# Decoder layer on eight cores: the first half of the experts' combined sums goes over ScalarE, GpSimd and SyncE, and the experts' picks move to the front of their step

## The chip, the cores and the metric

The kernel runs on the 8 cores of one Trainium2 chip. Each core computes 2 of the 16 batch rows and needs nothing from the others. The time is the device time of the slowest core, in microseconds (us), taken several times; less is better.

## The reference, cut to what matters

A decoder layer: self-attention with a relative bias, cross-attention over a context of 120 tokens, and a feed-forward layer of experts, each with its residual sum. The change touches the end of the second and the end of the third.

```python
x = x + self_attention(layernorm(x))            # 16 heads, relative bias
x = x + cross_attention(ctx, layernorm(x))      # softmax over 120 keys, then @ fc_w.T + fc_b
# experts, on layernorm(x) in groups of t = 32 tokens:
logits = einsum('bgtd,des->bgtes', grouped, controller) + tie
perm = (logits == max(logits, axis=-3))         # each expert set picks one token of the 32
dispatched = einsum('bgtd,bgtes->bgesd', grouped, perm)
inner = relu(einsum('bgesd,desf->bgesf', dispatched, f1) + bias)
intermediate = einsum('bgesf,esfd->bgesd', inner, f2)
out = einsum('bgesd,bgtes->bgtd', intermediate, perm)   # "combine"
x = x + out
```

A core holds 2 x 512 tokens of 512 numbers, all float32.

## The kernel before, in words

The program is written by hand. Three blocks follow one another (`self_attention`, `cross_attention`, `expert_ffn`); in each, every engine has its own instruction list, and the engines meet only at semaphores. Between two blocks all engines wait for each other, so a block ends with the last engine's last instruction.

**The tokens** lie in `tokens` (`x` in the code): 128 partitions, 8 tiles (`TILES`) of 128 tokens, 512 numbers each. All sums are made in place there.

**The end of `cross_attention`.** A loop over `n` runs through 32 steps and a tail of 15 (`STEPS + TAIL`). In the tail the last output tile is computed, and, beside it, batch row 0 is made ready for the experts. Step 38 (`LOGITS_AT`) on TensorE makes the controller's logits (L953, 4 matmuls into the bank `ca_ps_m`) and then the last output tile (L1012, 24 matmuls into `ca_ps_fc`). On VectorE step 39 (`PICK_AT`) holds three things, in this order: `add_output` of the last tile (L1117, needs the 24 matmuls), `statistics` of the tile before it (L1055), and `pick_tokens` (L1073 logits + tie, L1076 the greatest of each group of 32, L1078 the comparison that writes `shared_pick`). Nothing else is left in this block after them. The first thing that TensorE does in the next block is to transpose `shared_pick` (L1418).

**The start of `expert_ffn`.** ScalarE and GpSimd split the normalised tokens in a high and a low part (L1604, L1363), TensorE transposes the picks, runs 8 transposes to no purpose but to be busy (L1426), and dispatches tokens to experts (L1439); VectorE places the picks (L1542), takes statistics (L1505, L1508), copies results (L1499), and normalises batch row 1 (L1513), for which it needs `rstd`, made by GpSimd (L1368, L1370).

**The middle.** `inner_layer` (L1449) and `outer_layer` (L1464) run for 32 quads of experts; the outer layer's columns are done in three parts (`COLUMNS`: 256, 128 and 128 wide). While TensorE does parts 1 and 2, ScalarE copies each result out of PSUM (L1642), and VectorE turns part 0 and part 1 by 32x32 transposes in 16 + 8 pieces (L1579, function `turn`), into `rows` (`ff_wide`).

**The combine, at the end.** 16 visits `v`: first all 8 tiles for columns 0 to 255 (half 0), then all 8 tiles for columns 256 to 511 (half 1). A visit is 4 matmuls on TensorE, one for each group of 32 tokens (L1487; the trace has two records for each), into one of three banks `ff_ps_f`, one addition on VectorE that reads the bank and `tokens` (L1592), and one store to HBM. Half 0 needs the 16 pieces of part 0, half 1 needs all 32 pieces. The 8 pieces of the last part are turned one in each visit of half 0, ahead of that visit's addition:

```python
for v in range(HALVES * TILES):
    u = combine_at(v)
    if v < TILES:
        turn(PARTS - 1, range(v * PIECES[-1] // TILES, (v + 1) * PIECES[-1] // TILES))
    half, n = divmod(v, TILES)
    dve.wait_ge(f_full, u + 1)
    sums = x_rows[:, n, half_of(half)]
    nc.vector.tensor_tensor(sums, sums, ps_f[u % 3][:, 0:HALF], ALU.add).then_inc(f_free[u % 3], 1)
```

The addition's end frees the bank (`f_free`), and ScalarE, which does no other work by then, waits for the same semaphore and issues the store (L1649). TensorE can be three visits ahead of the additions at most. SyncE's last step waits until all 16 stores have landed.

Of the kernel before, what the change touches and what calls it, by code (L numbers as in the profile page):

```python
# [7 lines left out]
ALU = mybir.AluOpType  # L8
# [770 lines left out]
def cross_attention(nc, x, w, cross, experts):  # L779
# [11 lines left out]
    TILES = B * T  # L791
# [11 lines left out]
    PICK_AT = LOGITS_AT + 1  # L803
# [34 lines left out]
    with ExitStack() as ctx:  # L838
        sb = lambda name, shape, dt=F32: ctx.enter_context(nc.sbuf_tensor("ca_" + name, shape, dt))
        ps = lambda name: ctx.enter_context(nc.psum_tensor("ca_" + name, [P, 512], F32))  # L840
        sem = lambda name: ctx.enter_context(nc.semaphore("ca_" + name))
# [9 lines left out]
        logit, best = sb("logit", [P, L]), sb("best", [P, L // TG])  # L851
# [197 lines left out]
        @block.vector  # L1049
        def _(dve):  # L1050
            def statistics(t):

                dve.wait_ge(fc_free, t + 1)
                if t >= T:
                    nc.vector.bn_stats(experts.stats[:, t - T, :], x[:, 1, t - T, :]).then_inc(s_stats, 1)  # L1055
                    return
                nc.vector.bn_stats(stats[:, t, :], x[:, 0, t, :]).then_inc(s_stats, 1)
                if t == T - 1:
                    dve.wait_ge(s_stats, T)
                    for i in range(T):  # L1060
                        nc.vector.bn_aggr(mv[:, i, :], stats[:, i, :]).then_inc(s_mv, 1)

            def normalise(t):
                dve.wait_ge(s_rstd, 1)
                nc.vector.tensor_scalar(experts.xn[0][:, t, :], x[:, 0, t, :], mv[:, t, 0:1], rstd[:, t:t + 1],
                                        ALU.subtract, ALU.mult).then_inc(normed, 1)

            def pick_tokens():

                bank, free = filled(dve, ("el",))  # L1070
                by_group = lambda ap: ap.rearrange("p (g t) -> p g t", t=TG)
                dve.wait_ge(ctrl_loaded, 64)
                nc.vector.tensor_tensor(by_group(logit[:]), by_group(bank[:]),  # L1073
                                        tie[:].unsqueeze(1).to_broadcast([P, L // TG, TG]), ALU.add).then_inc(free, 1)
                freed(dve, use_of["el",])
                nc.vector.tensor_reduce(best[:], by_group(logit[:]), X, ALU.max).then_inc(best_ready, 1)  # L1076
                dve.wait_ge(best_ready, 1)
                nc.vector.tensor_tensor(by_group(experts.pick[:, 0:L]), by_group(logit[:]),  # L1078
                                        best[:].unsqueeze(2).to_broadcast([P, L // TG, TG]),
                                        ALU.is_equal).then_inc(picked, 1)  # L1080

            def greatest(n):

                slot = n % PROBS
                dve.wait_ge(s_full, n + 1)
                nc.vector.tensor_reduce(top[:, slot, :],
                                        ps_s[n % SCORE_BANKS][:, 0:G * S].rearrange("p (a s) -> p a s", s=S), X, ALU.max
                                        ).then_inc(top_ready, 1)
                dve.wait_ge(top_ready, n + 1)
                if n >= PROBS:  # L1090
                    dve.wait_ge(exp_done, G * (n - PROBS + 1))
                nc.vector.tensor_scalar(ntop[:, slot, :], top[:, slot, :], -SCALE, None, ALU.mult).then_inc(ntop_ready, 1)  # L1092

            def invert(n):
                dve.wait_ge(exp_done, G * (n + 1))
                if n >= PROBS:
                    dve.wait_ge(prob_ready, n - PROBS + 1)
                nc.vector.reciprocal(rtotal[:, n % PROBS, :], total[:, n % PROBS, :]).then_inc(rtotal_ready, 1)  # L1098

            def take_tokens(b, k):  # L1100
                bank, free = filled(dve, ("x", b, k))
                nc.vector.tensor_copy(xnT[b][:, k, :], bank[:]).then_inc(free, 1)

            def low_output(i):
                bank, free = filled(dve, ("w", i))
                dve.wait_ge(o_high, i + 1)
                half, u = i % 2, i // 2
                space = slice(half * BY_BANK, (half + 1) * BY_BANK)
                nc.vector.tensor_tensor(oT[:, u % 2, 1, space, :].rearrange("p r n -> p (r n)"), bank[:],  # L1109
                                        oT[:, u % 2, 0, space, :].bitcast(F32).rearrange("p r n -> p (r n)"),  # L1110
                                        ALU.subtract).then_inc(free, 1)

            def add_output(u):
                dve.wait_ge(fc_full, u + 1)
                dve.wait_ge(x_biased, u + 1)
                b, t = divmod(u, T)
                nc.vector.tensor_tensor(x[:, b, t], x[:, b, t], ps_fc[:], ALU.add).then_inc(fc_free, 1)  # L1117

            greatest(0)
            for n in range(STEPS + TAIL):  # L1120
                if n + 1 < STEPS:
                    greatest(n + 1)
                if n < STEPS:
                    invert(n)
                m = n - TURN_LAG - 1
                if 0 <= m < STEPS and on_vector(m):
                    take_probs(dve, nc.vector.tensor_copy, m)

                for use in pieces(n - 1):
                    if use[0] == "x":  # L1130
                        take_tokens(*use[1:])
                    elif use[0] == "w":
                        low_output(use[1])
                i = n - FC_AT - 1
                if 0 <= i < FC_PIECES:

                    dve.wait_ge(fc_high, i + 1)
                    some = slice(i * PAIRS // FC_PIECES, (i + 1) * PAIRS // FC_PIECES)
                    nc.vector.tensor_tensor(fc_split[:, 1, some], fc[:, some], fc_split[:, 0, some].bitcast(F32),
                                            ALU.subtract).then_inc(fc_low, 1)  # L1140
                for u, j, _ in fc_pieces(n - 1):
                    if j == FC_PIECES - 1:
                        add_output(u)
                for u, j, _ in fc_pieces(n - 2):
                    if j == FC_PIECES - 1 and u < TILES - 1:
                        statistics(u)
                if 0 <= n - NORM_AT < T:
                    normalise(n - NORM_AT)
                if n == PICK_AT:
                    pick_tokens()  # L1150

        @block.scalar
        def _(act):
# [54 lines left out]
def expert_ffn(nc, x, x_out, w, experts):  # L1208
# [9 lines left out]
    TILES = B * T  # L1218
# [31 lines left out]
    with ExitStack() as ctx:  # L1250
# [60 lines left out]
        f1_loaded, f2_loaded = ring("f1_l", QUADS - F1_AHEAD), ring("f2_l", F2_RING)  # L1311
        early_loaded = ring("early_l", len(EARLY) // 2)
        rows_ready, stored = sem("rows_r"), sem("stored")

        x_rows = x[:].rearrange("p b t d -> p (b t) d")
        out_rows = x_out.rearrange("b (t p) d -> (b t) p d", p=P)
# [3 lines left out]
        def _(sp):  # L1320
# [22 lines left out]
            for turn in range(F2_RING, len(OUTER) - len(EARLY)):  # L1343
                sp.wait_ge(d_full, outer_at(outer_of(turn - F2_RING)) + 1)
                load_f2(f2_at(outer_of(turn)), outer_of(turn))
                if turn < F2_RING + F1_FIRST:
                    load_f1(turn - F2_RING + F1_LAST)
                if 0 <= turn - F2_RING - F1_AHEAD + 1 < F1_MORE // 2:

                    first = 2 * (turn - F2_RING - F1_AHEAD + 1)  # L1350
                    for i in (first, first + 1):
                        sp.wait_ge(f_full, hidden_at(F1_FIRST + i) + 1)
                        load_f2(f1_more[:, i].rearrange("p c n -> p (c n)"), EARLY[0] + 2 * i, 2)
            sp.wait_ge(stored, 16 * HALVES * TILES)

        @block.gpsimd
        def _(pool):
# [14 lines left out]

            pool.wait_ge(m_full, logits_at(B - 1) + 1)
            nc.gpsimd.memset(inner[:], 0.0).then_inc(cleared, 1)

        @block.tensor
        def _(pe):
# [125 lines left out]
        def _(dve):  # L1503
# [81 lines left out]
            for v in range(HALVES * TILES):  # L1585
                u = combine_at(v)
                if v < TILES:
                    turn(PARTS - 1, range(v * PIECES[-1] // TILES, (v + 1) * PIECES[-1] // TILES))
                half, n = divmod(v, TILES)
                dve.wait_ge(f_full, u + 1)  # L1590
                sums = x_rows[:, n, half_of(half)]
                nc.vector.tensor_tensor(sums, sums, ps_f[u % 3][:, 0:HALF], ALU.add).then_inc(f_free[u % 3], 1)  # L1592

        @block.scalar
        def _(act):
# [41 lines left out]
            for m in range(QUADS, len(OUTER)):  # L1637
# [4 lines left out]
                nc.scalar.copy(y[part][:, :, q:q + some],  # L1642
                               ps_d[u % 3][:, 0:WIDTHS[0]].rearrange("p (q n) -> p n q", q=some)
                               ).then_inc(d_free[u % 3], 1)
            for v in range(HALVES * TILES):
                half, n = divmod(v, TILES)
                u = combine_at(v)
                act.wait_ge(f_free[u % 3], u // 3 + 1)
                act.dma_start(out_rows[n, :, half_of(half)], x_rows[:, n, half_of(half)]).then_inc(stored, 16)  # L1649
# [141 lines left out]
```

## Time and profile before

| | |
|---|---|
| median of 3 runs | 471.02 us (470.03 to 491.76) |
| the profiled execution | 473.19 us |
| its slowest core's span (core 4) | 471.3 us |
| spans of the 8 cores | 464.4 to 471.3 us |
| busy share of the span, core 4 | TensorE 92%, its weight loads 69%, VectorE 65%, ScalarE 65%, GpSimd 21% |

The span runs from a core's first to its last instruction. The profiled execution's time is 1.9 us more than its slowest span. Line numbers (L1579) are those of the kernel before. "PEclk" is the clock that TensorE was granted, as a share of full speed.

### The profile page before, as it was taken

The page shows a single profiled execution, that of the slowest core. Times are in us where ns is not written, and L with a number is a line of the kernel's source. Part 1 is how long each engine was busy: PE and PEld are TensorE (multiplying, and loading weights), DVE is VectorE, ACT ScalarE, POOL GpSimd, SP SyncE. Part 2 cuts the span into 40 slices and gives each one's busy share as a digit, 9 for nine tenths or more (in the row PEclk, how much of TensorE's full clock was granted, in tenths as well). Part 3 has the DMA queues.
Part 4 walks back from the last instruction along what each step waited for, and adds up shares of the span by engine and source line. Part 5 has one row for each costly group of instructions (what it writes and reads, how often), then busy time and mean ns, then how long its engine had stood idle before and what let it go on. Part 6 is the DMA issues. An engine that isn't in the chain of part 4 may idle for free. (4 is left out here: it accounts for less than half of the span.)

```text
span 471.3 us, 8898 instructions; the slowest of 8 cores (464.4 to 471.3 us)
## 1 busy us (share of the span) xinstructions
PE 432.5 (92%) x2980; PEld 325.9 (69%) x2980; DVE 305.9 (65%) x696; ACT 305.6 (65%) x882; POOL 98.3 (21%) x100
## 2 busy tenths in 40 slices
PE   7799999999999999997868899999896879999995
PEld 6577886858677676864354577777674646999962
DVE  4575588788888887776488555555622734444895
ACT  1444388788888888985587766666330546888750
POOL 2332100141051010102263424435200632000000
PEclk9899999999999999999988999999999799999998
DMA  7668914846758474300072750000000023869224
GB/s 201 217 145 220 203 39 108 233 98 149 161 162 181 126 165 106 74 2 1 1 226 57 258 147 33 2 2 1 1 1 0 24 88 90 246 168 238 65 79 146
DMA packets 41739, 52.63 MB, mean 112 GB/s; under 512 B 5743, under 2 KB 25327, under 8 KB 41695
## 3 DMA queue, kind: packets, MB, share of 16 engines
q1 hardware_dynamic: 39391, 49.96, 40.2%
q10 hardware_dynamic: 2304, 2.10, 1.3%
q8 instruction: 25, 0.41, 0.4%
q14 instruction: 19, 0.16, 0.1%
HBM read 33.17 MB, written 2.10 MB: 75 GB/s over the span
## 5 line engine op out<-in xcount | busy, mean ns | idle before, releaser
L688 ACT ACTIVATE sa_prob<-sa_prob,sa_top 128x512 f32<-128x512 f32 x128 | 91.8, 719 | 19.2 <-DVE sa_top L591 18.8
L591 DVE CUSTOM_DVE_ANT_0 sa_prob<-sa_ps_s,sa_bias 128x512 f32<-128x512 f32 x128 | 84.5, 686 | 17.7 <-PE sa_ps_s L384 12.6
L394 PEld LDWEIGHTS sa_ps_t<-shared_ident,sa_prob 128*128 128x128 f32 x512 | 61.8, 140 | 23.5 <-ACT sa_prob L688 8.4
L394 PE MATMUL sa_ps_t<-shared_ident,sa_prob 128*128 128x128 f32 x512 | 76.9, 274 | 0.7 <-ACT shared_y L529 0.7
L1170 ACT ACTIVATE ca_prob<-ca_ps_s,ca_ntop 128x120 f32<-128x120 f32 x128 | 44.5, 363 | 26.3 <-DVE ca_ntop L1092 25.9
L384 PE MATMUL sa_ps_s<-sa_stack 128*128 128x512 f32 x128 | 60.3, 474 | 0.6 <-DVE sa_top L591 0.6
L1012 PE MATMUL ca_ps_fc<-ca_fc_split,ca_oT 128*128 128x512 f32 x192 | 52.4, 412 | 0.0
L529 DVE COPY shared_y<-sa_ps_t 128x512 f32<-128x512 f32 x62 | 42.7, 688 | 12.8 <-PE sa_ps_t L394 12.6
L529 ACT COPY shared_y<-sa_ps_t 128x512 f32<-128x512 f32 x66 | 37.6, 577 | 14.8 <-PE sa_ps_t L394 14.0
L340 PE MATMUL sa_ps_m<-early_xT_high,sa_w_parts 128*128 128x512 f32 x128 | 41.5, 406 | 2.5 <-DVE sa_xT_low L614 2.5
L918 POOL TENSOR_TENSOR ca_prob<-ca_prob,ca_rtotal 128x480 f32<-128x480 f32 x32 | 31.6, 987 | 55.3 <-DVE ca_rtotal L1098 55.3
L1012 PEld LDWEIGHTS ca_ps_fc<-ca_fc_split,ca_oT 128*128 128x128 f32 x192 | 34.1, 189 | 9.1 <-issue 3.0
L1632 ACT ACTIVATE ff_inner<-ff_ps_f,shared_bias 32x32 f32<-32x32 f32 x128 | 35.8, 279 | 6.9 <-PE ff_ps_f L1449 5.4
L304 POOL TENSOR_TENSOR tokens<-tokens,sa_o 128x512 f32<-128x512 f32 x8 | 10.3, 1284 | 141.4 <-DVEq L608 141.4
L1109 DVE TENSOR_TENSOR ca_oT<-ca_ps_m,ca_oT 128x512 fp32r<-128x512 f32 x16 | 11.1, 692 | 40.0 <-ACT ca_oT L1182 40.0
L1571 DVE COPY shared_y<-ff_ps_d 128x256 f32<-128x256 f32 x32 | 19.1, 601 | 25.9 <-PE ff_ps_d L1464 25.9
L1464 PE MATMUL ff_ps_d<-late_f,ff_inner 128*128 128x128 f32 (+1 forms) x192 | 33.4, 311 | 0.4 <-issue 0.4
L411 PE MATMUL sa_ps_m<-shared_y,cross_xn 128*32 128x512 f32 x256 | 30.6, 598 | 1.1 <-ACT shared_y L529 1.1
L340 PEld LDWEIGHTS sa_ps_m<-early_xT_high,sa_w_parts 128*128 128x128 f32 x128 | 24.5, 196 | 6.1 <-POOL sa_w_parts L285 2.7
L984 PE MATMUL ca_ps_t<-shared_ident,ca_prob 128*120 128x128 f32 x128 | 20.7, 286 | 7.5 <-DVE ca_probT L1046 6.6
L1170 ACT ACTIVATION_READ_ACCUMULATOR ca_prob<-ca_ps_s,ca_ntop 128x1 f32 x128 | 26.5, 207 | 0.0
L1449 PEld LDWEIGHTS ff_ps_f<-ff_wide,shared_y 128*128 128x128 f32 x192 | 24.8, 192 | 2.3 <-DVE ff_wide L1499 1.2
(155 smaller groups left out, 782.9 us busy)
## 6 DMA issues: line engine op xcount, KB each, us to landing
sa_stack<-sa_split SPq DMA_DIRECT2D x128, 128.0 KB, 2.4
sa_bias<-in_skewed SPq DMA_DIRECT2D x16, 448.0 KB, 4.4
late_f<-in_f SPq DMA_DIRECT2D x48, 128.0 KB, 2.9
shared_y<-in_f SPq DMA_DIRECT2D x24, 256.0 KB, 4.1
late_f<-in_f SPq DMA_DIRECT2D x16, 256.0 KB, 5.4
ca_fc<-in_fc SPq DMA_DIRECT2D x4, 512.0 KB, 6.6
out<-tokens ACTq DMA_DIRECT2D x16, 128.0 KB, 1.8
tokens<-in_x SPq DMA_DIRECT2D x4, 256.0 KB, 3.9
```

Of the source, the lines that this page charges most:

```text
L340: mm = nc.tensor.matmul(ps_m[i % 2][:], w_parts[:, which, w_part, k, :], xT_parts[x_part][:, b, k, :], start=(k == 0 and term == 0), stop= ...
L384: nc.tensor.matmul(ps_s[n % 3][:], stack[:, hh % STACKS, 0, t * P:(t + 1) * P], stack[:, hh % STACKS, 1, :], start=True, stop=True).then_i ...
L394: tr = nc.tensor.transpose(ps_t[m % 3][:, t * P:(t + 1) * P], prob[:, h % PROBS, t, j * P:(j + 1) * P], ident[:])
L411: mm = nc.tensor.matmul(ps_m[i % 2][a * DK:(a + 1) * DK, :], v[:, b, j, f:f + DK], probT[:, (cc * G + a) % TURNED, j, :], start=(j == 0), ...
L529: copy(probT[:, h % TURNED, j, :], ps_t[m % 3][:]).then_inc(t_free[m % 3], 1)
L591: nc.vector.tensor_tensor_reduce(prob[:, hh % PROBS, t, :], ps_s[n % 3][:], bias[:, h % BIASES, off:off + L], -1.0, -LOWEST, ALU.add, ALU.min,
L688: nc.scalar.activation(tile, tile, ACT.Exp, bias=top[:, n % (2 * T):n % (2 * T) + 1], scale=-1.0, accum_out=total[:, cc, t, a:a + 1]).then ...
L918: nc.gpsimd.tensor_tensor(prob[:, n % PROBS], prob[:, n % PROBS], rtotal[:, n % PROBS].unsqueeze(2).to_broadcast([P, G, S]), ALU.mult).the ...
L1012: mm = nc.tensor.matmul(ps_fc[:], oT[:, u % 2, o_part, r, :], fc_split[:, fc_part, r, :], start=(r == 0 and i == 0), stop=(r == PAIRS - 1 ...
L1170: op = nc.scalar.activation(prob[:, slot, a, :], ps_s[n % SCORE_BANKS][:, a * S:(a + 1) * S], ACT.Exp, bias=ntop[:, slot, a:a + 1], scale= ...
L1464: mm = nc.tensor.matmul(out[:, columns], inner[:, q + i, :], f2_at(m)[:, columns], start=True, stop=True)
L1632: op = nc.scalar.activation(inner[mine, q, a * GROUPS:(a + 1) * GROUPS], ps_f[u % 3][mine, a * GROUPS:(a + 1) * GROUPS], ACT.Relu, bias=bi ...
```

## The change

1. In `cross_attention`, VectorE's `pick_tokens()` is called first in its step 39, ahead of the last `add_output` and of `statistics`, not last.
2. In `expert_ffn`, half 0 of the combine is no longer added by VectorE, which in visits 0 to 7 only turns its piece. ScalarE copies each bank to a buffer `held` (two slots of 128x256, in the place of `logit`, which is free by then), waits for its own copy and frees the bank; GpSimd adds the slot to `tokens`; SyncE issues the store. From the third copy on ScalarE waits for the addition that read the slot before. Half 1 stays as it was: VectorE adds, ScalarE issues the stores.

```diff
             for n in range(STEPS + TAIL):
+                if n == PICK_AT:
+                    pick_tokens()
                 if n + 1 < STEPS:
                     greatest(n + 1)
...
-                if n == PICK_AT:
-                    pick_tokens()
...
+        sums_copied, sums_added = sem("sums_copied"), sem("sums_added")
+        held = logit[:].rearrange("p (s n) -> p s n", s=HALVES)
...
         @block.sync
+            for n in range(TILES):
+                sp.wait_ge(sums_added, n + 1)
+                sp.dma_start(out_rows[n, :, half_of(0)], x_rows[:, n, half_of(0)]).then_inc(stored, 16)
             sp.wait_ge(stored, 16 * HALVES * TILES)
...
         @block.gpsimd
             nc.gpsimd.memset(inner[:], 0.0).then_inc(cleared, 1)
+            for n in range(TILES):
+                pool.wait_ge(sums_copied, n + 1)
+                sums = x_rows[:, n, half_of(0)]
+                nc.gpsimd.tensor_tensor(sums, sums, held[:, n % 2], ALU.add).then_inc(sums_added, 1)
...
         @block.vector
                 if v < TILES:
                     turn(PARTS - 1, range(v * PIECES[-1] // TILES, (v + 1) * PIECES[-1] // TILES))
+                    continue
                 half, n = divmod(v, TILES)
...
         @block.scalar
-            for v in range(HALVES * TILES):
+            for n in range(TILES):
+                u = combine_at(n)
+                act.wait_ge(f_full, u + 1)
+                if n >= 2:
+                    act.wait_ge(sums_added, n - 1)
+                nc.scalar.copy(held[:, n % 2], ps_f[u % 3][:, 0:HALF]).then_inc(sums_copied, 1)
+                act.wait_ge(sums_copied, n + 1)
+                act.sem_inc(f_free[u % 3], 1)
+            for v in range(TILES, HALVES * TILES):
                 half, n = divmod(v, TILES)
                 u = combine_at(v)
                 act.wait_ge(f_free[u % 3], u // 3 + 1)
```

## Rows read from the trace of the kernel before

**Rows 1.** Spans and mean granted clock of the cores

```profile
core 4: 471.3 us, clock 0.978
core 5: 464.4 us, clock 0.989
```

**Rows 2.** The chain of waits that ended last, core 4: start, duration, what

```profile
440.85 7.01 DVE ff_wide L1579 x12
...
461.65 0.63 DVE ff_wide L1579
...
462.32 5.48 PE ff_ps_f L1487 x64
...
467.83 0.42 DVE tokens L1592
```

**Rows 3.** Timeline of core 4 around the start of the experts' block

```profile
355.24 6.16 PE L1012 MATMUL ca_ps_fc<-ca_fc_split,ca_oT 128*128 128x512 f32 x24
...
361.44 0.69 DVE L1117 TENSOR_TENSOR tokens<-tokens,ca_ps_fc 128x512 f32<-128x512 f32 x1 [8.34 <-PE ca_ps_fc L1012]
362.04 0.69 DVE L1055 BATCH_NORM_STATS2 shared_stats<-tokens 128x6 f32<-128x512 f32 x1
362.65 0.68 DVE L1073 TENSOR_TENSOR ca_logit<-ca_ps_m,shared_tie 128x512 f32<-128x512 f32 x1
...
364.08 0.69 DVE L1078 TENSOR_TENSOR shared_pick<-ca_logit,ca_best 128x512 f32<-128x512 f32 x1
...
365.09 1.09 PE L1418 MATMUL ff_ps_f<-shared_ident,shared_pick 128*128 128x128 f32 x4 [3.69 <-PEq L838]
```

**Rows 4.** Timeline of core 4 at the end

```profile
456.03 0.69 DVE L1579 STREAM_TRANSPOSE ff_wide<-shared_y 128x512 f32<-128x512 f32 x1
...
462.32 5.45 PE L1487 MATMUL ff_ps_f<-ff_wide,shared_pick 128*32 128x256 f32 x64 [1.81 <-DVE ff_wide L1579]
```

**Rows 5.** Instructions of GpSimd by form: count, busy us, mean ns

```profile
L1363 POOL TENSOR_TENSOR ff_split<-shared_y,ff_split 128x512 fp32r<-128x512 f32 x8 | 10.0, 1284 | 11.7 <-ACT ff_split L1604 8.3 <-DVE shared_y L1513 3.4
...
L1368 POOL TENSOR_SCALAR ff_veps<-ff_mv 128x4 f32<-128x4 f32 x1 | 0.2, 235 | 0.0
```

**Rows 6.** ScalarE's copies of line L1642: ns min/median/max, first and last start

```profile
L1642 ACT COPY shared_y<-ff_ps_d x32: 377/389/416, 440.6 to 454.5; 128x256 f32<-128x256 f32 x32
```

**Rows 7.** Stretches of core 4: length, busy of each engine, PEclk, DMA share

```profile
361.50:365.00 3.50, 0.00 (x0) 0.00 (x0) 3.20 (x5) 0.00 (x0) 0.00 (x0) 0.78 0.00 0
365.00:370.20 5.20, 5.11 (x18) 4.60 (x19) 2.94 (x8) 2.75 (x5) 3.85 (x5) 0.50 0.18 50
...
462.30:465.60 3.30, 3.28 (x32) 1.63 (x36) 1.54 (x4) 0.00 (x0) 0.00 (x0) 0.52 0.36 122
```

**Rows 8.** The chain of core 5 at the same place

```profile
456.52 3.88 PE ff_ps_f L1487 x64
...
460.42 0.42 DVE tokens L1592
```

**Rows 9.** Timeline of core 4, first microseconds of the experts' block

```profile
365.83 2.51 POOL L1363 TENSOR_TENSOR ff_split<-shared_y,ff_split 128x512 fp32r<-128x512 f32 x2 [0.68 <-ACT ff_split L1604]
...
366.82 0.68 DVE L1505 BATCH_NORM_STATS2 shared_stats<-tokens 128x6 f32<-128x512 f32 x1
...
371.07 1.91 DVE L1513 TENSOR_SCALAR shared_y<-tokens,ff_mv,ff_rstd 128x512 f32<-128x512 f32 x4
```

**Rows 10.** The same of core 6

```profile
361.61 0.63 PE L1418 MATMUL ff_ps_f<-shared_ident,shared_pick 128*128 128x128 f32 x4 [3.69 <-PEq L838]
...
366.23 1.00 DVE L1513 TENSOR_SCALAR shared_y<-tokens,ff_mv,ff_rstd 128x512 f32<-128x512 f32 x2 [0.18 <-POOL ff_rstd L1370]
```

**Rows 11.** Timeline of GpSimd in the cross-attention, core 4

```profile
244.04 2.30 POOL L924 TENSOR_TENSOR tokens<-tokens,ca_fcb 128x512 f32<-128x512 f32 x1
...
256.65 1.26 POOL L924 TENSOR_TENSOR tokens<-tokens,ca_fcb 128x512 f32<-128x512 f32 x1
```

**Rows 12.** Timeline of VectorE there

```profile
244.00 1.23 DVE L1139 TENSOR_TENSOR ca_fc_split<-ca_fc,ca_fc_split 128x1024 fp32r<-128x1024 f32 x1 [0.41 <-ACT ca_fc_split L1197]
```

## The prediction

> **What bounds the kernel now.** I read the spans first, then the chain of waits of the slowest core from its end backwards, then the timelines at the two places that the change touches. The slowest core is core 4 with 471.3 us, the fastest has 464.4 [rows 1]; the profiled execution took 473.19, so 1.9 lies around the span. It is 2.2 above the median of the runs shown (471.02), and what I work out on it I subtract from the median.
>
> At the end, the chain is VectorE from 440.85 on: it turns pieces at 7.01 / 12 = 0.584 us each, then has a piece and an addition in each visit of half 0, until the last piece ends at 461.65 + 0.63 = 462.28; then TensorE's 64 records of half 1 (5.48 us), then one addition [rows 2]. TensorE stood idle for 1.81 us before half 1, and what it waited for was the piece, not the additions [rows 4]. So in half 0 VectorE is the bound, and each addition that sits between two pieces is on the path.
>
> At the border of the blocks, TensorE's last work of the cross-attention ends at 355.24 + 6.16 = 361.40, and it starts again at 365.09, 3.69 us later. In between only VectorE works: the last sum (361.44), the statistics (362.04), and the three instructions of the picks (362.65 to 364.08 + 0.69 = 364.77), the last of the block [rows 3]. The logits that the picks need were ready at about 355.3, since on TensorE their matmuls stand ahead of the 24 that start at 355.24.
>
> **The picks, moved ahead.** No work is added or taken away. They can start at about 355.3 on a VectorE that has idled since its last sum (the idle time before 361.44 is 8.34 us) and are done by 355.3 + 2.1 = 357.5, four microseconds before the last sum can start. What was queued behind them is only that sum and the statistics, and neither is held up. The cover is thus TensorE's 6.16 us; without it they would cost their 2.12 us again. VectorE's last instruction is then the statistics, at 362.04 + 0.69 = 362.73, and with the 0.32 that lay between 364.77 and TensorE's start at 365.09 it starts at 363.05. The other engines are done earlier. **Gain: 2.04 us**, and everything behind moves with it, as nothing there waits for a transfer issued before the border.
>
> **Half 0 without additions on VectorE.** Removed: 8 additions. The last 7 pieces take 462.28 - 456.03 = 6.25 us with them, 0.89 each [rows 4], against 0.584 for a piece alone. The first of the 8 starts at about 455.13: 24 pieces at 0.584 from 440.85 end at 454.87, and ScalarE's last copy of L1642, for which it waits too, at 454.5 + 0.39 [rows 6], with 0.2 for the waits. Then 8 pieces at 0.584 to 0.62 end between 459.8 and 460.1, and I take 459.95. **Gain: 2.3 us**, if TensorE can start half 1 then.
>
> Added, in time of the kernel before. ScalarE: a copy of 128x256 from PSUM is 0.39 us, and its queue is free from 454.95 on. GpSimd: an addition of 128x256. The trace has none; the nearest is 128x512 with two inputs in SBUF, 1.284 us, and a 128x4 instruction shows 0.235 of fixed time [rows 5]. Halved it is 0.64, with the fixed part kept (1.284 + 0.235) / 2 = 0.76; the bounds are 0.64 and, if width did not count at all, 1.28. I take 0.7, as width has mattered in every pair of rows of that engine. SyncE: 8 store issues, in nobody's way, its loads of weights being issued long before.
>
> The new chain runs copy, addition, and the copy two tiles later. The first copy runs from 455.15 to 455.55; for GpSimd's reaction I allow 0.2, an estimate a little under the 0.32 of the border, and it adds from 455.75 on, one each 0.75. Copy n waits for addition n-2, so copy 7 ends at 455.75 + 5 x 0.75 + 0.7 + 0.5 = 460.7. TensorE is at most three visits ahead of the copies: visit 8, the first of half 1, needs the bank of copy 5 (459.2), and visit 10 that of copy 7. With half 1 starting at 460.0, visit 10 comes at 461.0 to 461.4. Thus the additions fit, with 0.3 to 0.7 to spare; they would start to bite at 0.8 to 0.88 us for one. The last addition ends near 461.7, its store lands long before the last store of half 1. What is late next is half 1 itself: TensorE, then VectorE's additions, then the stores.
>
> **TensorE's clock.** On core 4 it was granted 0.78 of full speed in the idle stretch at the border and 0.50 until 370.2; at the end it was 1.00 until 462.3, then 0.52 until 465.6 [rows 7]. These are the levels of 1.2 and 2.4 GHz. Before each fall TensorE had been idle (3.69 us; and 1.81 us, after a stretch in which it worked about half of the time, waiting for VectorE's additions). On core 5, whose clock was full there, half 1 took 3.88 and not 5.48 us [rows 8]. Of these 1.60 us about 0.5 come back behind it: the time from the last addition's end to the span's end is 471.3 - (467.83 + 0.42) = 3.05 on core 4 and 464.4 - (460.42 + 0.42) = 3.56 on core 5, where eight stores are squeezed into a shorter time. Net 1.1. At the border, core 4 needs 371.07 - 365.09 = 5.98 us from TensorE's start to the normalisation [rows 9]; core 6, whose four transposes took 0.63 and not 1.09 us, as the full clock was granted, 366.23 - 361.61 = 4.62, where it waits for GpSimd's rstd, which no clock changes [rows 10]. So at most 1.36.
> With the change the idle time at the border falls to 1.65 us, and at the end to about 1.1 us with visits spaced at 0.7 and not at 0.92. Both make a fall less likely, neither excludes one, and the slowest of 8 cores counts. From the bounds 0 and 2.46 I take the middle: **1.2 us**.
>
> **Sum:** 2.04 + 2.3 + 1.2 = 5.5 us. 471.0 - 5.5 = **465.5**. With no gain from the clock 466.7, with all of it 464.2.
>
> **The rivals.**
> *Neither the clock nor anything else helps:* both edits give what they show and TensorE falls to 1.2 GHz in the same places: 466.7.
> *GpSimd becomes the bound.* If an addition takes 1.28 and not 0.7, copy 7 ends at 455.75 + 5 x 1.33 + 1.28 + 0.5 = 464.2, visits 10 to 15 take 6 x 0.685 after that, and half 1 ends at 468.3, where it ended at 467.8: the second edit costs 0.5, the first still gives 2.0, total 469.5. For it: a GpSimd instruction's time is rough. Against it: 128x4 costs a fifth of 128x512.
> *VectorE and GpSimd shut each other out (slower).* The trace has one such case: the addition L924 took 2.30 us where it started beside VectorE's 128x1024 subtraction, and 1.26 elsewhere [rows 11, 12]. That subtraction reads two operands in SBUF. If the 8 pieces and the 8 additions took turns, the pieces would end at 459.95 + 8 x 0.7 = 465.5, half 1 would start 3.2 us later than now, and with the picks' 2.0 the total is 1.2 above: 472.2. It decides from 0.55 us of blocking for each addition on (2.04 + 2.3 given back). Against it: a piece reads one operand in SBUF, and so does the statistics instruction L1505, which took 0.68 in the midst of a GpSimd subtraction [rows 9], as its fellow L1055 did beside an idle GpSimd (0.69) [rows 3].
> The Trainium skill (SBUF — State Buffer, section Who interferes with whom) has the same division: a VectorE instruction with two SBUF inputs, or one in a two-port mode, holds an exclusive lock against GpSimd, and one with a single SBUF input in the ordinary mode does not. By that rule a piece is safe as long as it runs in the ordinary mode, and the trace agrees as far as 512 elements in 0.584 us go, one in 1.14 ns; in a two-port mode the rule would give this rival's 472.2.
> *The picks give nothing,* since something else held the block open: 467.6 with half of the clock's gain, 468.7 without. Against it: no other engine has work after 361.4.
>
> **How the numbers follow.** Forecast with part of the clock's gain, from 464.2 to 466.5: 0.52. No gain from the clock: 0.22. GpSimd the bound, wholly or partly (467 to 469.5): 0.1. Picks without effect: 0.05. Shut out (472.2): 0.05. The rest 0.06, half of it below 464 (the fall of the clock was dearer on other cores than on these two). The range is 463.8 to 469.5, from a little below the full gain of the clock up to the bound of GpSimd. A difference of 2% (9.4 us) is about the smallest that a measurement of this kernel tells from no change; faster by that needs less than 461.6, for which no row gives a reason (0.03), and slower needs over 480.4, twice what the worst rival costs (0.02).
>
> **What would show each step.** Right: the picks' instructions at about 6 us before the last L1117, and TensorE's idle time at the border near 1.65 us; in half 0, pieces back to back every 0.6 us, and half 1 starting some 4.9 us after the first of them and not 7.2; GpSimd's 8 additions at 0.64 to 0.76; TensorE going through half 1 without a pause at the third visit. Wrong: pieces longer than 0.7 us while GpSimd adds (shut out); a wait of TensorE for ScalarE's copy, and of that for GpSimd, ahead of visit 10 (GpSimd the bound); PEclk 0.5 at the same two places (no gain from the clock). The prediction fails above all if the clock falls at a new place, or if the slowest core of other executions is made slow before 355 us, which the change doesn't touch.

## The result and the profile after

The changed kernel takes 464.04 us (median of 10 runs, 463.45 to 485.87), the kernel before 470.74 in the same session. The ratio is 0.9866, with a 95% interval of 0.9852 to 0.9879: 6.3 us faster (5.7 to 7.0). The forecast was 465.5. Ratios here and below leave out executions in which one die ran at a lower clock, and microseconds beside them are worked out on 470.2, the median of what is left of the kernel before.

The spans of the changed kernel lie close together: the fastest and the slowest core.

```profile
core 4: 459.9 us, clock 0.992
core 5: 461.8 us, clock 0.991
```

Core 4, the slowest before, is now the fastest [rows 1]; which core is last differs between executions. All rows of after are of core 5. Its line numbers in the experts' block are 11 or 12 higher than those of the kernel before (L1487 is L1498). In the rows PE is TensorE, PEld its weight loads, DVE VectorE, ACT ScalarE, POOL GpSimd and SP SyncE; a q behind a name is that engine's queue. A timeline row has the start, the busy time and the instruction, and in brackets the engine's idle time before it and what ended that.

The border of the blocks, timeline, to be read beside [rows 3]:

```profile
352.45 6.16 PE L1012 MATMUL ca_ps_fc<-ca_fc_split,ca_oT 128*128 128x512 f32 x24
353.05 0.69 DVE L1073 TENSOR_TENSOR ca_logit<-ca_ps_m,shared_tie 128x512 f32<-128x512 f32 x1 [2.75 <-PE ca_ps_m L953]
...
354.49 0.69 DVE L1078 TENSOR_TENSOR shared_pick<-ca_logit,ca_best 128x512 f32<-128x512 f32 x1
358.64 0.69 DVE L1117 TENSOR_TENSOR tokens<-tokens,ca_ps_fc 128x512 f32<-128x512 f32 x1 [3.46 <-PE ca_ps_fc L1012]
359.25 0.69 DVE L1055 BATCH_NORM_STATS2 shared_stats<-tokens 128x6 f32<-128x512 f32 x1
...
360.26 0.63 PE L1429 MATMUL ff_ps_f<-shared_ident,shared_pick 128*128 128x128 f32 x4 [1.65 <-PEq L838]
...
364.87 1.92 DVE L1524 TENSOR_SCALAR shared_y<-tokens,ff_mv,ff_rstd 128x512 f32<-128x512 f32 x4 [0.16 <-POOL ff_rstd L1376]
```

The picks are done at 355.18, 3.46 us before the last sum can start. TensorE's idle time is 1.65 us and was 3.69: 2.04 less. Its four transposes take 0.63 and not 1.09 us, so the clock stayed full, and from its start to the normalisation it is 4.61 us and not 5.98 [rows 9]; what ends the wait there is GpSimd's rstd, as on core 6 before [rows 10].

The end, chain of waits, beside [rows 2]:

```profile
434.65 7.01 DVE ff_wide L1590 x12
...
450.11 3.65 DVE ff_wide L1590 x6
453.76 0.04 issue
453.80 3.89 PE ff_ps_f L1498 x63
457.69 0.02 issue
457.71 0.42 DVE tokens L1604
```

And the timeline at the same place, beside [rows 4]:

```profile
449.40 5.62 POOL L1385 TENSOR_TENSOR tokens<-tokens,ff_logit 128x256 f32<-128x256 f32 x8 [63.91 <-ACT ff_logit L1662]
...
453.73 0.37 ACT L1662 COPY ff_logit<-ff_ps_f 128x256 f32<-128x256 f32 x1 [0.31 <-POOL tokens L1385]
453.80 3.34 PEld L1498 LDWEIGHTS ff_ps_f<-ff_wide,shared_pick 128*32 128x32 f32 x64 [1.53 <-DVE ff_wide L1590]
453.80 3.85 PE L1498 MATMUL ff_ps_f<-ff_wide,shared_pick 128*32 128x256 f32 x64 [1.03 <-DVE ff_wide L1590]
```

The pieces run one after the other at 0.61 us each beside GpSimd's additions, of which one starts every 5.62 / 8 = 0.70 us. Half 1 is still started by the last piece, and TensorE idles 1.03 us for it and not 1.81. ScalarE's last copy ends at 454.10, before TensorE's third visit of half 1 needs its bank. Half 1 takes 3.89 and not 5.48 us.

The granted clock (the column before the last two), beside [rows 7]: the first microseconds of the experts' block, and half 1.

```profile
360.25:365.00 4.75, 4.17 (x23) 3.21 (x24) 3.66 (x10) 3.13 (x6) 3.82 (x5) 1.00 0.19 55
...
453.80:457.70 3.90, 3.85 (x64) 1.94 (x64) 2.95 (x7) 0.30 (x1) 1.23 (x2) 1.00 0.77 257
```

It was 0.50 and 0.52 before. Half 1 took 3.87 to 3.90 us on all 8 cores; before it had taken 3.88 on two and 5.14 to 5.48 on six.

### The profile page after: what moved, and what is told of

Its sections match the earlier page's. It is cut to its first block and busy times, and to the rows that moved or that the text cites. A ratio compares the mean times of both kernels' runs of the same rounds, so it can differ in the third digit from the quotient of the medians.

```text
span 461.8 us, 8920 instructions; the slowest of 8 cores (459.9 to 461.8 us)
## 1 busy us (share of the span) xinstructions
PE 426.5 (92%) x2980; PEld 321.8 (70%) x2980; DVE 303.6 (66%) x688; ACT 309.2 (67%) x890; POOL 103.8 (22%) x108
## 3 DMA queue, kind: packets, MB, share of 16 engines
q10 hardware_dynamic: 1152, 1.05, 0.7%
## 5 line engine op out<-in xcount | busy, mean ns | idle before, releaser
L340 PE MATMUL sa_ps_m<-early_xT_high,sa_w_parts 128*128 128x512 f32 x128 | 40.4, 397 | 1.0 <-DVE sa_xT_low L614 1.0
```

What stands on the lines that cost most here:

```text
L340: mm = nc.tensor.matmul(ps_m[i % 2][:], w_parts[:, which, w_part, k, :], xT_parts[x_part][:, b, k, :], start=(k == 0 and term == 0), stop= ...
```

## The experiments

**The two parts, each alone.** First the picks: `picks_only` moves the three lines of `pick_tokens()` to the front of step 39 in the kernel before, and nothing else.

> Only the picks are moved ahead; half 0 keeps its additions on VectorE. If the gain is the sum of the schedule and the clock: 2.0 us from the order and 1.2 to 1.4 from the full clock in the first microseconds of the experts' block, so 3.2 to 3.4 us below the kernel before (ratio 0.993), TensorE idle 1.65 us at the border, 4.6 us from its start to the normalisation on every core, and half 1 still at 1.2 GHz on most cores (5.1 to 5.5 us). If the clock gives nothing: 2.0 us (ratio 0.9957). If something else held the block open: no gain, and all 6.3 us come from the sums.

The same kernel was measured a second time, and the ratio is from there.

> The picks moved alone, once more, since too few runs of it could be compared: 3.3 us below the kernel before (ratio 0.993) if order and clock add up, 2.0 (0.9957) if the clock gives nothing.

Measured: ratio 0.9925 (0.9901 to 0.995), 3.5 us (2.4 to 4.7). In the first profile TensorE idles 1.65 us at the border on every core and needs 4.61 to 4.63 us to the normalisation. Its core 5, in the timeline:

```profile
359.81 0.63 PE L1418 MATMUL ff_ps_f<-shared_ident,shared_pick 128*128 128x128 f32 x4 [1.65 <-PEq L838]
...
364.44 1.00 DVE L1513 TENSOR_SCALAR shared_y<-tokens,ff_mv,ff_rstd 128x512 f32<-128x512 f32 x2 [0.18 <-POOL ff_rstd L1370]
```

and the start of half 1 on the same core, in its chain:

```profile
455.69 3.88 PE ff_ps_f L1487 x64
```

Half 1 took 5.35 to 5.47 us on three cores and 3.87 to 3.92 on five: with the visits as they were, the clock still fell on some. The expectation had most cores there, as before; why it was fewer is not shown, and a part of the 3.5 us may come from it.

From TensorE's start at the border to its start of half 1 are 455.69 - 359.81 = 95.88 us here, 462.32 - 365.09 = 97.23 before, and 453.80 - 360.26 = 93.54 in the changed kernel. Nothing between differs but the two things in question. So 1.35 us are the clock's at the border on core 4 (forecast: at most 1.36), and 2.34 the pieces' (forecast: 2.3). The other cores bear the pieces' share out: all 8 need 95.86 to 95.89 here and 93.54 to 93.59 in the changed kernel. The clock's share differs by core: before, the 8 cores needed 96.19 to 97.26 us, so it was 0.3 to 1.4. Core 6, which [rows 10] show at the full clock up to the normalisation, is no exception. It needed 97.06 us, and its clock fell a little later:

```profile
370.00:372.00 2.00, 2.00 (x7) 1.53 (x6) 0.69 (x1) 0.58 (x1) 2.00 (x3) 0.50 0.18 15
```

Then the sums: `sums_only` is the changed kernel with the picks back in their old place.

> Only half 0's additions go over ScalarE and GpSimd; the picks stay last. Schedule and clock: 2.3 us from the pieces without additions and 1.1 from half 1 at the full clock (3.88 us on every core), so 3.4 us below the kernel before (ratio 0.9928), with the border as before (3.69 us idle, 1.2 GHz behind it). If the clock gives nothing: 2.3 us (ratio 0.995). If the clock at the end was kept up by what the picks did, half 1 is at 5.1 to 5.5 us here.

Measured: ratio 0.9945 (0.9928 to 0.9961), 2.6 us (1.8 to 3.4), the forecast of 3.4 at the interval's edge. The 2.3 us without the clock lie inside it too, so the time alone doesn't settle whether the clock helped here; the profile does. Half 1 took 3.87 to 3.90 us on every core, so with the new visits the clock at the end doesn't hang on the picks; the border had 3.69 us idle on every core. The two parts add up: 3.5 + 2.6 = 6.1, against 6.3 together.

**The clock alone.** `busy_both` leaves order, waits and additions of the kernel before and gives TensorE transposes to no purpose in its two idle stretches; `busy_tail` has only the second group.

```diff
@@ cross_attention, behind TensorE's loop
+            for _ in range(24):
+                nc.tensor.transpose(ps_s[0][:, 0:P], ident[:], ident[:])
@@ expert_ffn, TensorE, combine
                 half, n = divmod(v, TILES)
+                if v == TILES:
+                    for _ in range(12):
+                        nc.tensor.transpose(ps_m[0][:, 0:P], ident[:], ident[:])
                 if n == 0:
                     pe.wait_ge(rows_ready, sum(PIECES[:1 if half == 0 else PARTS]))
```

> The kernel before, with transposes to no purpose on TensorE alone: 24 behind its last matmul of the cross-attention and 12 ahead of half 1, each group shorter than the idle time there; no order, wait or addition is changed. If the clock is a term of its own: 1.1 us at the end and 1.3 at the border, 2.4 us below the kernel before (ratio 0.995), half 1 at 3.88 us and 4.6 us to the normalisation on every core. If the full clock in the changed kernel was a side show: ratio 1.0. If the order of work alone explains the gain, also 1.0.

> The kernel before with the 12 transposes to no purpose ahead of half 1 alone. The clock's term at the end by itself: half 1 at 3.88 us on every core, 1.1 us below the kernel before (ratio 0.9977), and the border as before with 1.2 GHz behind it. If the stores bound the end: half 1 is shorter and the span is not.

Measured: 0.9954 (0.9936 to 0.9973) for both, 2.2 us (1.3 to 3.0), and 0.9972 (0.9959 to 0.9986) for the end alone, 1.3 us (0.7 to 1.9). With both, every core took 0.63 us for the four transposes and 4.62 to 4.63 to the normalisation; half 1 took 3.87 to 3.90 us on every core with both and 3.87 to 3.94 with the end alone. Core 0 with both, and with the end alone:

```profile
457.68 3.88 PE ff_ps_f L1492 x64
```

```profile
458.55 3.94 PE ff_ps_f L1490 x55
```

With both, the slowest core, 3, still lost its clock once, behind the normalisation. It needed 97.17 us from the border to half 1, where the seven others needed 95.86 to 95.90:

```profile
372.00:374.00 2.00, 2.00 (x6) 1.54 (x6) 0.99 (x2) 0.58 (x1) 2.00 (x3) 0.50 0.31 89
```

So the transposes did not secure all of the clock's gain in this execution. Work that computes nothing thus gives a good third of the changed kernel's gain. The clock is a term of its own, and its two places are worth about 0.9 (2.2 - 1.3) to 1.35 us at the border and 1.3 at the end. The Trainium skill (TensorE: Matmul & The Clock Gate, section Part 1: The HAM clock gate) says that the throttled state is the default and that activity releases it; these two kernels agree, with 3.88 against 5.48 us for the same matmuls.

**GpSimd's margin.** `pool_twice` makes an addition cost double.

```diff
                 sums = x_rows[:, n, half_of(0)]
+                unused = inner[:].rearrange("p q n -> p (q n)")[:, n * HALF:(n + 1) * HALF]
+                nc.gpsimd.tensor_tensor(unused, held[:, n % 2], held[:, n % 2], ALU.add)
                 nc.gpsimd.tensor_tensor(sums, sums, held[:, n % 2], ALU.add).then_inc(sums_added, 1)
```

> The changed kernel, and ahead of each of GpSimd's 8 additions a second one of the same width whose result nobody reads, so that one costs 1.4 us and not 0.70. By the theory that the additions fit only while one is shorter than 0.8 to 0.88 us: copy 7 ends 5 x 1.4 + 1.4 + 0.5 = 8.9 us after the first addition's start and not 4.7, TensorE pauses ahead of visits 8, 9 and 10, half 1 ends about 3.5 us later, 467.4 at the full clock and up to 469 if the pauses cost it. By the rival that GpSimd is nowhere near the bound: 464.

Measured: 0.9924 (0.9906 to 0.9941), 3.6 us below the kernel before and 2.7 above the changed one; median 466.84. That is 0.6 below the lower end of the expectation, as the pair takes 1.27 and not 1.4 us. In its timeline (core 3) TensorE waits 0.60 us for ScalarE's release of a bank in visit after visit, the last time ahead of the last six visits:

```profile
457.63 0.37 ACT L1664 COPY ff_logit<-ff_ps_f 128x256 f32<-128x256 f32 x1 [0.89 <-POOL tokens L1387]
458.07 0.74 POOL L1387 TENSOR_TENSOR tokens<-tokens,ff_logit 128x256 f32<-128x256 f32 x1
458.11 2.92 PE L1500 MATMUL ff_ps_f<-ff_wide,shared_pick 128*32 128x256 f32 x48 [0.60 <-ACTq L1666]
```

On core 7 the last six visits took 5.18 us and not 2.97: there the pauses had cost the clock as well. That is the rival of the slow GpSimd, in the form it would have had. At 0.70 us it doesn't decide. The additions took 0.74 to 0.75 us each, beside the pieces and after them.

**Do VectorE and GpSimd shut each other out?** `two_inputs` puts instructions with two SBUF operands in the place of the 8 pieces, and leaves out the turning of the last part.

```diff
                     at = COLUMNS[part].start + i * PIECE
+                    if part == PARTS - 1:
+                        old = y[part][:, i * PIECE:(i + 1) * PIECE, :].rearrange("p d (h e) -> p d h e", e=2)
+                        nc.vector.tensor_tensor(rows[:, :, at:at + PIECE, :].rearrange("p h d e -> p d h e"), old, old,
+                                                ALU.max).then_inc(rows_ready, 1)
+                        continue
```

> The changed kernel, with the 8 pieces of half 0 replaced by VectorE instructions of the same 512 elements that read two operands in SBUF (the greater of a piece and itself, not turned, so part of the output is left unturned). If VectorE and GpSimd shut each other out as soon as VectorE reads two SBUF operands: pieces and additions take turns, 8 x (0.69 + 0.70) = 11.1 us from the first piece on and not 4.8, 6.3 us later than the changed kernel: 470. If they only share: 0.69 for a piece and no more than 1 us later, 465.

Measured: 0.997 (0.9954 to 0.9985), 1.4 us below the kernel before and 4.9 above the changed one. The timeline of its core 3:

```profile
449.14 8.64 DVE L1592 TENSOR_TENSOR ff_wide<-shared_y 128x512 f32<-128x512 f32 x8
...
449.62 8.75 POOL L1385 TENSOR_TENSOR tokens<-tokens,ff_logit 128x256 f32<-128x256 f32 x8 [63.91 <-ACT ff_logit L1667]
...
457.83 6.61 PE L1498 MATMUL ff_ps_f<-ff_wide,shared_pick 128*32 128x256 f32 x64 [3.92 <-DVE ff_wide L1592]
```

The first of VectorE's instructions starts before any addition; then they overlap. Narrower windows show where the next ones end, first VectorE's, then GpSimd's:

```profile
449.14 0.65 DVE L1592 TENSOR_TENSOR ff_wide<-shared_y 128x512 f32<-128x512 f32 x1
449.14 1.81 DVE L1592 TENSOR_TENSOR ff_wide<-shared_y 128x512 f32<-128x512 f32 x2
449.14 2.96 DVE L1592 TENSOR_TENSOR ff_wide<-shared_y 128x512 f32<-128x512 f32 x3
```

```profile
449.62 0.78 POOL L1385 TENSOR_TENSOR tokens<-tokens,ff_logit 128x256 f32<-128x256 f32 x1 [63.91 <-ACT ff_logit L1667]
449.62 1.93 POOL L1385 TENSOR_TENSOR tokens<-tokens,ff_logit 128x256 f32<-128x256 f32 x2 [63.91 <-ACT ff_logit L1667]
```

By itself the new form takes 0.65 us, no more than a piece. After that the ends alternate: GpSimd 450.40, VectorE 450.95, GpSimd 451.55, VectorE 452.10, and so on to the end, although no semaphore ties the one to the other. One of each takes 1.13 to 1.15 us. So they take turns, as the first theory had it, but a turn is cheaper than its 1.39, which added whole durations. Back to back, VectorE's start every 0.60 us (L1117 and L1055 in [rows 3]) and GpSimd's every 0.70, which makes about 1.30, an estimate; what hides the remaining 0.15 is not shown. Half 1 started 97.39 us after the border and not 93.54, so 3.85 us of the loss are the turns'. The rest is the clock's: TensorE was idle for 3.92 us, and half 1 then took 6.61, of which 1.5 came back behind the last addition.

`free_gpsimd` looks at a second pair: VectorE's normalisation, which takes 1.92 / 4 = 0.48 us for as many elements as a piece turns in 0.61 (not half of it, as the expectation says), and GpSimd's subtraction. In the kernels before and after, GpSimd waits until the normalisation is over. This kernel takes that wait away (and has the statistics first, as below):

```diff
                     nc.gpsimd.tensor_tensor(rstd[:, b + 1], veps[:], minus_half[:], ALU.pow).then_inc(s_rstd, 1)
-                    pool.wait_ge(normed, T * (b + 1))
```

> The changed kernel with the statistics ahead of the last sum, and without GpSimd's wait for the four normalisations ahead of its third subtraction (L1369), which held it idle for 2.03 us. If nothing is shared between the engines: the third subtraction starts 2.0 us earlier, TensorE's 0.85 us wait for it goes, 0.85 us below stats_first (463.5), so 462.6. If the normalisation (L1524, 0.48 us for 512 elements, twice the rate of a piece) and GpSimd shut each other out: one of the two takes its time behind the other, the four normalisations stretch from 1.9 to over 3 us, and the time is between 463.0 and 464.5.

Measured: 0.9947 (0.9928 to 0.9965), 2.5 us below the kernel before and about 4 above the same kernel with the wait; more than either theory had, although the second has the mechanism right. Its timeline, core 5:

```profile
363.74 4.12 POOL L1369 TENSOR_TENSOR ff_split<-shared_y,ff_split 128x512 fp32r<-128x512 f32 x3
363.80 4.79 DVE L1523 TENSOR_SCALAR shared_y<-tokens,ff_mv,ff_rstd 128x512 f32<-128x512 f32 x4 [0.16 <-POOL ff_rstd L1376]
...
369.93 3.75 PE L1449 MATMUL ff_ps_d<-ff_picked,ff_split 128*128 128x512 f32 x8 [2.70 <-DVE ff_wide L1509]
```

The four normalisations take 4.79 us and not 1.92. Here too the ends alternate: in narrower windows the subtractions end at 365.03, 366.44 and 367.86, and a normalisation 0.28 us behind each. One of each takes 1.41 us, where a subtraction in a row of its own takes 1.25 and a normalisation 0.48. TensorE stands behind VectorE (2.70 us), with the clock lost after it (8 matmul records in 3.75 us, 2.25 in the changed kernel).

The Trainium skill (SBUF — State Buffer, section Who interferes with whom) puts the line where these runs put it: a piece with a single SBUF operand was not slowed beside GpSimd, the two-operand instruction and the normalisation, whose operation it lists as able to enter a two-port mode, were. It calls the shared pair of ports an exclusive lock. The alternating ends agree; the 1.15 us of a pair, against about 1.30 for the two back to back, leave room for a part of an instruction that runs outside of it.

**A step further.** `stats_first` takes the changed kernel and moves the statistics too ahead of the last sum.

```diff
+                for u, j, _ in fc_pieces(n - 2):
+                    if j == FC_PIECES - 1 and u < TILES - 1:
+                        statistics(u)
                 for u, j, _ in fc_pieces(n - 1):
                     if j == FC_PIECES - 1:
                         add_output(u)
-                for u, j, _ in fc_pieces(n - 2):
-                    if j == FC_PIECES - 1 and u < TILES - 1:
-                        statistics(u)
```

> The changed kernel, and in step 39 the statistics of the seventh tile too go ahead of the last sum. By the theory that at the border whatever VectorE does behind the last sum is on the path, and whatever it does ahead of it is hidden: 0.6 us below the changed kernel, so 6.9 below the kernel before (ratio 0.9853), TensorE idle about 1.05 us. By the rival that the border is held by something else once the picks are gone (another engine, or the waits between the blocks): the same as the changed kernel (0.9866).

> The statistics ahead of the last sum, beside the changed kernel on the same chip. If the 0.6 us that TensorE's idle time at the border lost (1.65 to 1.05) is a gain: 0.6 below the changed kernel's median. If it goes under in the end, behind the stores: the same within 0.2.

> The changed kernel once more, on the same chip as the next one, as its yardstick: ratio 0.9866 to the kernel before, 464.0.

Measured: 0.9861 (0.9841 to 0.9881) the first time; beside the changed kernel on the same chip 0.9858 (0.9839 to 0.9876) against 0.9866 (0.9841 to 0.9892). TensorE's idle time at the border is 1.04 to 1.05 us and was 1.65, so the step does what it says, and the 0.4 us between the ratios can't be told from nothing. One thing that can eat it is seen in the second profile, on its slowest core, 4, and on core 7 in the same stretches:

```profile
361.00:368.20 7.20, 5.14 (x21) 3.08 (x19) 6.64 (x16) 4.75 (x9) 5.09 (x6) 1.00 0.12 34
368.20:371.50 3.30, 3.30 (x11) 2.57 (x11) 1.39 (x2) 1.04 (x2) 3.15 (x3) 0.51 0.40 133
```

```profile
361.00:368.20 7.20, 5.16 (x24) 3.13 (x21) 6.77 (x16) 4.99 (x10) 5.07 (x6) 1.00 0.13 36
368.20:371.50 3.30, 3.12 (x16) 2.28 (x16) 1.79 (x3) 1.90 (x4) 3.30 (x3) 1.00 0.23 73
```

Both cores did the same work until then, with TensorE busy 5.1 of 7.2 us, and only on one did the clock fall. From the border to half 1 that core needs 94.66 us and core 0, the next slowest, 94.97; core 7 and the five others need 93.55 to 93.59, as all 16 cores of the changed kernel's two profiles do (93.54 to 93.59). That such a fall decides the median was not tested.

## Why the prediction was right, point by point

- **The picks: 2.04 us forecast, 2.04 measured** (3.69 to 1.65 us idle, on every core). The cover held: they ended 3.46 us before the last sum.
- **The pieces: 2.3 forecast, 2.34 measured,** by the distance from the border to half 1.
- **GpSimd's addition: 0.7 taken out of 0.64 to 1.28, 0.75 measured, one every 0.70.** The forecast had one every 0.75, with 0.05 between two. The chain of copy and addition ended in time, and the last copy 5.2 us after the first piece's start (forecast 5.6). The bound of 0.8 to 0.88 us for one is that distance from start to start; by the same sum it is 0.75 to 0.82 for the addition itself. `pool_twice` shows that the rival's mechanism is real, and what it takes to wake it.
- **The clock: 1.2 us taken from 0 to 2.46; this term was mis-sized.** The step "from the bounds 0 and 2.46 I take the middle" failed: the full clock came at both places, on all 8 cores: 1.35 us at the border, and at the end 1.6 in half 1 less the 0.6 that came back, so 1.0 (`busy_tail` has 1.3, 0.7 to 1.9). With all of it, the prediction's own gain is 6.8 us, a little above the 6.3 measured. That its 464.2 lies beside the measured 464.04 is in part luck: it counts from 471.02, and the kernel before, measured beside the changed one, had 470.74. The terms then make 2.04 + 2.34 + 1.35 + 1.0 = 6.7, within the interval of 5.7 to 7.0; they are taken from core 4 of one execution, in which the clock had fallen in full at both places. On the 8 cores of that execution the fall behind the border cost 0.3 to 1.4 us, and half 1 was slow on six. The reason for the middle, that the slowest of 8 cores counts and one fall is enough, was not borne out in that profile, nor in the one of `after_again`; the idle times of 1.65 and 1.03 us left the clock up on each of the 16 cores.
- **What comes back at the end: 0.5 forecast.** From the last addition to the span's end there are 461.8 - 458.13 = 3.67 us and were 3.05, so 0.6 came back. The other 8 stores' new queue can't be told apart from the faster half 1 in that, since `busy_tail`, with all stores on ScalarE's queue, has 466.7 - 462.93 = 3.77 on core 0.
- **The slower rival** (shut out) was rightly tied to the number of SBUF operands, and with two of them the engines do take turns. Its price was too high: an addition holds VectorE up by 1.15 - 0.60 = 0.55 us and not by 0.7, and what the lost clock adds was not in it. Its 472.2 would have been about 469, the time of `two_inputs`.

## What to carry to other kernels

In a block that ends with one engine's list, sort that list by what each entry waits for: whatever is ready while another engine is still at work belongs ahead of the entry that waits for that work. When a shorter wait of TensorE is forecast, price the clock with it, from rows of the same matmuls at either level: here it gave about a third of the gain. Before work moves to GpSimd, look at what VectorE runs beside it. Here the pieces (one SBUF operand, 0.61 us) kept their pace, and the instructions with two SBUF operands and the normalisations (0.48 us) did not; look for a slowed pair in the trace of before.

## What was not expected of the hardware

- GpSimd (128x256, two SBUF operands) and VectorE (128x512, two SBUF operands) alternate strictly without a semaphore between them, one of each in 1.13 to 1.15 us, against 0.70 and 0.60 from start to start where nothing holds them up.
- Four normalisations of 128x512 stretched from 1.92 to 4.79 us beside three subtractions of GpSimd, which themselves took 4.12 us and not 3 x 1.25: they alternate too, and VectorE bears nearly all of it.
- The clock fell on one core behind a stretch of 7.20 us in which TensorE had been busy for 5.14, and not on another where it had been busy for 5.16.
